# Half-height row tiles, two at a time, for the products of a layer's heads

**Profile.** How to read it: one execution, slowest core, us unless ns; L and a number is a source line. 1 busy time by engine, 2 the same in 40 slices (tenths; PEclk the granted TensorE clock), 3 DMA queues, 4 the chain that set the end, 5 groups by cost and what they waited for, 6 DMA issues and landing times. The chain is left out here.

```text
span 1264.9 us, 19412 instructions
## 1 busy us (share of the span) xinstructions
PE 1022.2 (81%) x5497; PEld 672.8 (53%) x5504; DVE 878.5 (69%) x1698; ACT 682.7 (54%) x1150; POOL 259.7 (21%) x290
## 2 busy tenths in 40 slices
PE   1899999990773667058999999999999999999880
PEld 0688877880321445023446656566566665665560
DVE  5578888886795797166786686766867668675326
ACT  4455555552784673005656665666656666556422
POOL 3114444452230554230000010000100001000013
PEclk9999999995896788558999999999999999999985
DMA  6533333320100022222222222222222122210007
GB/s 201 189 106 106 105 105 105 105 88 9 33 28 10 18 87 93 98 82 80 81 76 80 62 72 65 72 74 66 66 69 69 65 75 66 71 40 19 1 18 236
DMA packets 79695, 97.66 MB, mean 77 GB/s; under 512 B 39328, under 2 KB 60704, under 8 KB 75552
## 3 DMA queue, kind: packets, MB, share of 16 engines
q1 hardware_dynamic: 74208, 91.25, 23.8%
q10 hardware_dynamic: 5440, 5.83, 1.4%
HBM read 66.40 MB, written 30.15 MB: 76 GB/s over the span
## 5 line engine op out<-in xcount | busy, mean ns | idle before, releaser
L1568 DVE TENSOR_REDUCE heads_minus_max<-banks 128x1 f32<-128x512 f32 x512 | 342.3, 687 | 179.0 <-PE banks L1699 176.6
L1490 ACT ACTIVATE heads_prob<-banks 128x512 f32<-128x512 f32 x512 | 293.1, 595 | 194.7 <-PE banks L1687 184.5
L1699 PE MATMUL banks<-heads_k_stack,heads_q_stack 96*128 96x512 f32 x512 | 216.2, 427 | 42.7 <-DMA heads_k_stack<-k_scratch 38.4
L1687 PE MATMUL banks<-heads_q_stack,heads_k_stack 98*128 98x512 f32 x512 | 221.2, 434 | 8.4 <-DMA heads_q_stack<-heads_shift_lo 7.2
L1687 PEld LDWEIGHTS banks<-heads_q_stack,heads_k_stack 98*128 98x128 f32 x512 | 96.8, 189 | 121.4 <-ACT heads_prob L1490 93.1
L1699 PEld LDWEIGHTS banks<-heads_k_stack,heads_q_stack 96*128 96x128 f32 x512 | 100.4, 197 | 74.3 <-DMA heads_k_stack<-k_scratch 39.4
L1712 PE MATMUL banks<-heads_prob,heads_values 128*32 128x512 f32 x1024 | 137.2, 608 | 1.2 <-ACT heads_prob L1490 0.4
L1658 POOL TENSOR_TENSOR heads_var_eps<-heads_mv,heads_eps_c 128x4 f32<-128x4 f32 x8 | 1.6, 199 | 557.6 <-DVE heads_mv L1629 557.6
L1671 PE MATMUL banks<-heads_x_parts,weights 128*128 128x512 f32 x288 | 85.7, 409 | 3.2 <-DVE heads_x_parts L1587 3.2
L1671 PE MATMUL banks<-c_parts,weights 128*128 128x512 f32 x288 | 84.1, 404 | 0.0
L1671 PEld LDWEIGHTS banks<-heads_x_parts,weights 128*128 128x128 f32 x288 | 53.0, 192 | 25.4 <-ACT heads_gate_g L1524 5.9
(11 more groups left out here) (236 smaller groups left out, 1730.0 us busy)
## 6 DMA issues: line engine op xcount, KB each, us to landing
heads_q_stack<-q_scratch SPq DMA_DIRECT2D x64, 256.0 KB
heads_k_stack<-k_scratch SPq DMA_DIRECT2D x64, 256.0 KB
mask_in<-in_mask SPq DMA_DIRECT2D x8, 1024.0 KB, 5.6
k_scratch<-attend_k SPq DMA_DIRECT2D x64, 128.0 KB
v_scratch<-attend_v SPq DMA_DIRECT2D x32, 168.0 KB, 6.1
heads_values<-v_scratch SPq DMA_DIRECT2D x32, 168.0 KB, 12.5
ctx_in<-in_ctxT SPq DMA_DIRECT2D x8, 512.0 KB, 6.4
x<-in_x SPq DMA_DIRECT2D x8, 512.0 KB, 6.1
```

The costliest lines, as they stand in the source:

```text
L1490: nc.scalar.activation(prob[:, kc % 2, head, :], s2[st % 2], ACT.Exp, scale=0.25).then_inc(s["exp_done"], 1)
L1568: nc.vector.tensor_reduce(minus_max[:, ahead // 16 % 2, tile, head:head + 1], s1[st % 2], AX_X, ALU.max, negate=True).then_inc(s["max_done ...
L1687: nc.tensor.matmul(s2[st % 2], k_st[g][0:ROWS, head, kc * P:(kc + 1) * P], q_st[g][0:ROWS, head, :], start=True, stop=True).then_inc(s["s2 ...
L1699: nc.tensor.matmul(s1[st % 2], q_st[g][0:FULL, head, tile * P:(tile + 1) * P], k_st[g][0:FULL, head, :], start=True, stop=True).then_inc(s ...
```

**Timings so far.**

| what | us |
|---|---|
| median of 3 runs (lowest, highest) | 1268.26 (1265.88, 1269.09) |
| the profiled execution: time, span | 1266.7, 1264.9 |
| busy in the span: TensorE, VectorE, ScalarE, GpSimd | 1022.2, 878.5, 682.7, 259.7 |
| first and last Exp of the heads: start, end | 574.4, 1181.3 |
| VectorE waits for the two maxima of GpSimd | 5.6, 4.7 |

**Task.**

```python
# L1 attention, x normalised; S = 512, 16 heads, d = 16
scores = einsum('bhqd,bhkd->bhqk', Q, K) / sqrt(16)
x = x + softmax(scores) @ V (heads side by side) @ W_o.T + b_o
# L1 gates, over t = 8 batches; xt is the normalised x of a batch
ft = sigmoid(xt @ wf.T + c @ uf.T + bf)
it = sigmoid(xt @ wi.T + c @ ui.T + bi)
gt = tanh(xt @ wc.T + c @ uc.T + bc)
c  = ft * c + it * gt
x  = x + tanh(xn @ wo.T + c_final @ uo.T + bo)
# L0 feed-forward: fake-quantised with scale = sigmoid(clip) * max|x| / 127
```

**Change tried.** The stacks of a group of four heads lay at 96 and 98 rows of all partitions, one head beside the other. Now each head uses 48 and 50 rows, two heads in partitions 0 to 63 and two in 64 to 127, and s1 runs 30 steps ahead, so that the two products of a step lie in opposite halves. The long products are cut into an upper and a lower half that go alternately to two banks; after half of a job the halves exchange banks. The bursts, the copies from banks and the places of all jobs move to other steps; the normalised x and the gates have buffers of their own. Products without use ("idle") stand where the gates of earlier batches don't exist yet. The loops over batches are written out. In `quant_scale` the maximum over partitions is a product of ones with a diagonal of the row maxima, and a reduction of its bank on VectorE; the memsets for it move to GpSimd.

```diff
     def on_dve(dve, chain, between=None):
-        nc.vector.tensor_reduce(top, m["row_max"][:, col, 0:B], AX_X, ALU.max).then_inc(top_done, 1)
+        chain.link(nc.vector.tensor_reduce(top, m["row_max"][:, col, 0:B], AX_X, ALU.max))
+        nc.vector.tensor_scalar(diag, m["ident"][:, :], top, None, ALU.mult).then_inc(diag_done, 1)
         if between:
             between()
         dve.wait_ge(exp_done, 1)
         chain.link(nc.vector.tensor_scalar(one_e, e, 1.0, None, ALU.add))
         chain.link(nc.vector.reciprocal(sig, one_e))
-        dve.wait_ge(all_done, 1)
+        dve.wait_ge(all_full, 1)
+        chain.link(nc.vector.tensor_reduce(top_all, bank, AX_X, ALU.max))
         chain.link(nc.vector.tensor_tensor(part, sig, top_all, ALU.mult))
         chain.link(nc.vector.tensor_scalar(m["scales"][:, col, 0:1], part, 1.0 / QMAX, None, ALU.mult))
         chain.link(nc.vector.reciprocal(m["scales"][:, col, 1:2], m["scales"][:, col, 0:1]))
 
-    def on_pool(pool):
-        pool.wait_ge(top_done, 1)
-        nc.gpsimd.partition_all_reduce(top_all, top, P, REDUCE_MAX).then_inc(all_done, 1)
-        pool.wait_ge(all_done, 1)
-
-    return on_act, on_dve, on_pool
+    def on_pe(pe):
+        pe.wait_ge(diag_done, 1)
+        nc.tensor.matmul(bank, ones, diag, start=True, stop=True).then_inc(all_full, 1)
+
+    return on_act, on_dve, on_pe
...
-LEAD = 27
+LEAD = 30
+STRIP = 64
+TERM_ROWS = 3 * DH
+ROWS = TERM_ROWS + 2
+STACK_IN = 8 * 16
+
...
+SHARED = {4: ("T3", 1), 6: ("M1", 0), 10: ("A1", 1), 22: ("M2", 0), 26: ("T0", 0), 31: ("X0", 1), 34: ("X1", 1),
+          38: ("M3", 0), 42: ("T1", 0), 46: ("A0", 0), 52: ("M4", 0), 55: ("T2", 0)}
+
+
+PIECES = {"O": ((1, 16), (1, 18), (1, 19), (1, 20)),
+          "i": ((2, 23), (2, 24), (2, 27), (2, 28), (2, 30), (2, 32), (2, 35), (2, 36)),
+          "g": ((2, 40), (2, 43), (2, 44), (2, 47), (2, 48), (2, 50), (2, 51), (2, 54)),
+          "H": ((1, 58), (1, 59), (1, 60), (1, 62)),
+          "f": ((2, 2), (2, 3), (2, 7), (2, 8), (2, 11), (2, 12))}
+PIECE_AT = {st: (job, n, delta) for job, at in PIECES.items() for n, (delta, st) in enumerate(at)}
+
+
+TAKE_LONG = {13: ("f", 0, 2), 14: ("f", 1, 2), 37: ("i", 0, 2), 38: ("i", 1, 2), 55: ("g", 0, 2), 56: ("g", 1, 2),
+             63: ("H", 0, 1), 0: ("H", 1, 2)}
+BURST = 1
+OUT_AT = 2
+ADD = (21, 22)
+STATS, AGGREGATE, RSTD_AT, NORM = (23, 25), 26, 27, (28, 29)
+UPDATE = (57, 58)
+CUT_ACT = (59, 60)
+CUT_POOL = 60
...
+    def head_of(turn):
+
+        return turn % 4
+
+    def strip(head, rows):
+        return slice(STRIP * (head // 2), STRIP * (head // 2) + rows), head % 2
...
+                for j in range(2):
+                    def flat(st, lo, rows):
+                        return st[g][STRIP * j + lo:STRIP * j + lo + rows, :, :].rearrange("p h s -> p (h s)").bitcast(F32)
+                    q = m["q_scr"][b:b + 1, g, :, :, 2 * j:2 * j + 2].rearrange("o a d n s -> (o a d) (n s)")
+                    k = [m["k_scr"][b:b + 1, g, part, :, 2 * j:2 * j + 2].rearrange("o d n s -> (o d) (n s)")
+                         for part in range(2)]
+                    sp.dma_start(flat(q_st, 0, 2 * DH), q).then_inc(s["stack_in"], 16)
+                    sp.dma_start(flat(q_st, 2 * DH, DH), q[0:DH]).then_inc(s["stack_in"], 16)
+                    sp.dma_start(flat(k_st, 0, 2 * DH), k[0].unsqueeze(0).broadcast_to([2, DH, GH // 2 * S]))\
+                        .then_inc(s["stack_in"], 16)
+                    sp.dma_start(flat(k_st, 2 * DH, DH), k[1]).then_inc(s["stack_in"], 16)
...
+                if st % 16 == OUT_AT and 1 <= group <= NG * B:
...
+            def gate_terms(job, batch, c):
+                wx, wc = {"f": (WF, UF), "i": (WI, UI), "g": (WC, UC)}[job]
+                return [(W[w][:, a, k, c * P:(c + 1) * P], v[:, o, k, :], long_banks[c][:, :])
+                        for w, v in ((wx, x_parts[batch % 2]), (wc, c_parts)) for k in range(KC)
+                        for a, o in TERMS]
+
+            def row_terms(job, c):
+                src, w = (attn_parts, W[WO1]) if job[0] == "O" else (x_parts[job[1] % 2], W[WXO])
+                return [(src[:, a, k, tile * P:(tile + 1) * P], w[:, o, k, :],
+                         long_banks[c][:, (tile - 2 * c) * D:(tile - 2 * c + 1) * D])
+                        for tile in (2 * c, 2 * c + 1) for k in range(KC) for a, o in TERMS]
+
+            def run_piece(job, batch, n):
+                pieces = len(PIECES[job])
+                at = done(LONG_ORDER, (job, batch))
+                lists = [gate_terms(job, batch, c) if job in "fig" else row_terms((job, batch), c) for c in range(KC)]
+                size = 2 * len(lists[0]) // pieces
+                second = n >= pieces // 2
+                if n == 0:
+                    wait(pe, s["long_free"], 2 * (at - 1))
+                    if job == "O":
+                        pe.wait_ge(s["shared_free"], done(SHARED_ORDER, ("A1", batch)))
+                    if job == "H":
+                        pe.wait_ge(s["shared_free"], done(SHARED_ORDER, ("X1", batch)))
+                if job == "f" and n == 1:
+                    pe.wait_ge(s["state_lo"], KC * (batch + 1))
+                if n == pieces // 2:
+                    pe.wait_ge(s["half_full"], 2 * at)
+                from_ = size * (n - pieces // 2 * second)
+                for i in range(from_, from_ + size):
+                    for j in range(2):
+                        c = 1 - j if second else j
+                        rows = slice(STRIP * j, STRIP * (j + 1))
+                        stationary, moving, to = lists[c][i]
+                        last = nc.tensor.matmul(to, stationary[rows], moving[rows], start=(not second and i == 0),
+                                                stop=(second and i == len(lists[c]) - 1))
+                        if i == len(lists[c]) - 1:
+                            last.then_inc(long_full[c] if second else s["half_full"], 1)
+
+            def idle_products(count):
+
+                for _ in range(count):
+                    for j in range(2):
+                        rows = slice(STRIP * j, STRIP * (j + 1))
+                        nc.tensor.matmul(long_banks[j][:, :], W[WF][rows, 0, 0, 0:P],
+                                         W[WI][rows, 0].rearrange("p k d -> p (k d)"), start=True, stop=True)
+
+            idle_products(FIRST_IDLE)
+            for st, b in timeline():
...
-                    nc.tensor.matmul(s2[st % 2], k_st[g][0:ROWS, head, kc * P:(kc + 1) * P], q_st[g][0:ROWS, head, :],
+                    at, slot = strip(head, ROWS)
+                    nc.tensor.matmul(s2[st % 2], k_st[g][at, slot, kc * P:(kc + 1) * P], q_st[g][at, slot, :],
                                      start=True, stop=True).then_inc(s["s2_full"], 1)
...
-                    nc.tensor.matmul(s1[st % 2], q_st[g][0:FULL, head, tile * P:(tile + 1) * P], k_st[g][0:FULL, head, :],
+                    at, slot = strip(head, TERM_ROWS)
+                    nc.tensor.matmul(s1[st % 2], q_st[g][at, slot, tile * P:(tile + 1) * P], k_st[g][at, slot, :],
                                      start=True, stop=True).then_inc(s["s1_full"], 1)
...
-                if st % 4 == 0 and not (isinstance(b, int) and (n < 4 or n > STEPS * B)):
-
-                    before = (st - 4) % STEPS
+                if st % 4 == BURST and 4 <= n - BURST <= STEPS * B:
+
+                    before = (st - BURST - 4) % STEPS
                     g, kc = before // 16, before % 16 // 4
-                    pe.wait_ge(s["exp_done"], n)
+                    pe.wait_ge(s["exp_done"], n - BURST)
...
+                piece = long_piece(st, b)
+                if piece:
+                    run_piece(*piece)
+                elif b == -1 or st in PIECE_AT and (b, st) < (1, 57):
+                    if (b, st) > FIRST_LONG:
+                        pe.wait_ge(s["long_free"], 2 * done(LONG_ORDER, ("O", 0)))
+                    idle_products(1)
```

More of the change, by code:

```diff
@@ L775, with quant_scale @@
 WO1, WF, UF, WI, UI, WC, UC, WXO, UCO = range(9)
-def quant_scale(m, sb, which):
+def quant_scale(m, sb, which, ones, diag):
     nc, A, sem = m["nc"], m["A"], m["sem"]
-    exp_done, top_done, all_done = (sem(f"{which}_{k}") for k in ("exp_done", "top_done", "all_done"))
+    exp_done, diag_done, all_full = (sem(f"{which}_{k}") for k in ("exp_done", "diag_done", "all_full"))
     work = sb(f"{which}_work", [P, 8])
@@ L1188, in _ @@
         def _(pool):
-            on_pool(pool)
+            nc.gpsimd.memset(ones[:, :], 1.0).then_inc(s["ones_of_pool"], 1)
             pool.wait_ge(s["bo_in"], 16)
@@ new lines, with timeline @@
+PIECES = {"O": ((1, 16), (1, 18), (1, 19), (1, 20)),
[4 rows of a table added]
+PIECE_AT = {st: (job, n, delta) for job, at in PIECES.items() for n, (delta, st) in enumerate(at)}
[8 more added lines that the diff above has]
+CUT_POOL = 60
+def timeline():
+    return [(st, b) for b in range(-1, B + 2) for st in range(STEPS) if b >= 0 or st >= STEPS - LEAD]
```

(179 more changed lines are left out.)

304 lines of the change are left out of this document (88 added, 216 removed).

**Estimate beforehand.** The prediction took TensorE to set the pace in the heads, with VectorE nearly the limit after the change. Its terms summed as 1268 - 82 - 7 + 6 = 1185 us, range 1130 to 1255 us.

**After the run.** The edit saved 2.8% of the run time.

| | us |
|---|---|
| median after, 4 runs (lowest, highest) | 1231.64 (1230.36, 1233.25) |
| median before, 4 runs in the same series | 1267.07 |
| ratio, 95% interval | 0.9721 (0.97 to 0.9742) |
| span of the profiled execution, before and after | 1264.9, 1230.2 |
| busy after: TensorE, VectorE, ScalarE, GpSimd | 988.6, 886.1, 677.0, 251.7 |

The kernel is faster by 35 us, less than half of the 83 us forecast. One execution of the kernel in the last experiment ran in a slower state, over 1.5% above that kernel's fastest and at a lower granted clock, and is left out of its times. The span parts into three stretches, bounded by the first and the last exponential of the heads. (The last one before ends at 1184.6; the 1181.3 in the table ahead of the prediction is the end of an earlier one. With the right end a step took 1.19 us, where the prediction worked with 1.18.)

What follows compares the result with a forecast made beforehand.

Steps and rivals of the forecast that it cites:

- Products side by side: Heads: a step's two score products, in opposite array halves, run together; a step loses up to 0.23 us on TensorE.
- long products cut in half: Heads: half-height long products side by side, twice as many for the same columns, are neutral if they overlap.
- The pace between the maxima and TensorE: Heads: VectorE needs 0.87 us a step, nearly the limit; with two banks, 1.02 us a step, saving 82 us.
- Maxima by TensorE: Waits of 5.6 and 4.7 us in the table: maxima taken by TensorE save most of them, 7 us.
- What moved behind the last head: After the last head: gates of two batches now lie there and show their latencies, adding 6 us.
- TensorE's own work: Heads: if the score products go side by side, 0.95 us a step are left on TensorE.

Runs made afterwards that it cites:

- the last experiment: Score products for the maxima placed 28 steps ahead in place of 30, both in the same array half, against the changed kernel: 1291.43 us.

**Why the prediction was wrong.**

**Products side by side: right.** It was forecast that two score products in opposite halves of the array run at the same time, and that long products cut in half cost the same. They start 0.00 to 0.01 us apart where they had followed each other after 0.23 us, and six half-height products take 0.85 us as three full ones took 0.87. With one edit, the products for the maxima 28 steps ahead in place of 30, so that both lie in the same half, the kernel took 1291.43 us in place of 1231.64, and more than the 1267.07 before the change. The Trainium skill, "TensorEngine Tiling (Array Packing)", section Tiling Modes, says that different tiles can load weights and multiply in parallel; the trace agrees, with the starts named here.

**The pace between the maxima and TensorE: the step that failed.** The prediction took 1.02 us a step for all 512 steps, from VectorE's mean load of 0.87 us a step with two banks between the engines, and so 82 us of gain in the heads; 37.5 came. Undisturbed steps do run at that pace: from 620 to 720 us, where no update stands yet, 97 exponentials make 1.03 us a step. But a mean load says nothing of where the load stands: the change had put the whole update of the recurrent state, two runs of three operations of 0.69 us each, between three maxima, where before the two halves of the update lay some 30 steps apart. With two banks ahead TensorE waits 1.0 and 2.4 us there, in each of five batches, and behind it its granted clock falls from 2.4 to 1.2 GHz, for 3.6 to 10.4 us in a batch. **This stall is the main cause of the missed gain, and it cost the heads 33.2 of the 44.5 us that were missing there:** with the six operations set apart, a maximum between each two, and GpSimd held back, the clock was 1.00 from 620 to 1120 us, the stretch of the heads' exponentials took 539.5 us in place of 572.7 (610.2 before the change), which is 71 us of the 82 forecast, and the kernel took 1196.51 us in place of 1231.64. The two shares of the stall are read from rows: 17.4 us of waits, and 19 us of lower clock (a granted clock of 0.95, 0.93, 0.98 and 0.95 in the four windows of 100 us from 720 to 1120).

**GpSimd beside VectorE: not in the sum.** GpSimd's subtraction for the first half of the new state ran beside VectorE's multiplication for the second, which took 1.77 us in place of 0.69. With only GpSimd's work moved behind both halves of the update, it took 0.68 us on average, TensorE's longest wait for a maximum fell from 2.4 to 1.3 us, and the kernel took 1220.36 us, so that 11.3 us of the stall were GpSimd's. The Trainium skill, "SBUF — State Buffer", section "SBUF: two separate sides", says that a GpSimd operation that reads SBUF and a VectorE operation with two inputs in SBUF lock each other out for a whole instruction; the trace agrees: 1.77 us against 0.69, and the multiplication ended 0.55 us behind GpSimd's 743.02.

**Maxima by TensorE: right; the start gained more.** The two maxima over the partitions, taken by TensorE in place of GpSimd, were to save 7 us; the heads' phase begins 11.7 us earlier (517.6 in place of 529.3). From the reduction of the row maxima to the scale's reciprocal the first scale took 310.25 - 303.56 = 6.7 us, and now 306.76 - 304.04 = 2.7; the second 397.73 - 390.70 = 7.0, now 386.92 - 384.27 = 2.7: 8.3 us together. Most of the rest is one operation on VectorE, here before and after, that had stood beside GpSimd's memset of 3.51 us (309.67 to 313.18):

```profile
310.29 2.92 DVE L904 TENSOR_SCALAR ffn_up_rstd_s<-rstd,scales 128x32 f32<-128x32 f32 x1
```

```profile
306.79 0.24 DVE L902 TENSOR_SCALAR ffn_up_rstd_s<-rstd,scales 128x32 f32<-128x32 f32 x1
```

The memset is cut in two and lies elsewhere now; no run tested it alone. Another 8.2 us came from the lead-in of the heads, whose first exponential stands 36.9 us behind the phase's begin in place of 45.1; TensorE's clock was 0.50 from 529 to 580 us before, up to and past the first exponential, and was 1.00 from 540 us on after, with the products without use ahead of it. No run separates what these products did of this.

**What moved behind the last head: direction right, size wrong.** 6 us were put back for the gates of two batches, and 22.7 us came. The gates' products on TensorE between the last exponential and the end of the gates, after (L1646) and before (L1671):

```profile
L1646 PE MATMUL banks<-heads_x_parts,weights 64*128 64x512 f32 x144 | 20.4, 410 | 8.7 <-ACT heads_gate_i L1485 2.8 <-ACT last_xwo L1475 2.5 <-DVE x L1555 1.4
L1646 PE MATMUL banks<-c_parts,weights 64*128 64x512 f32 x144 | 19.0, 394 | 0.0
```

```profile
L1671 PE MATMUL banks<-c_parts,weights 128*128 128x512 f32 x48 | 13.2, 409 | 0.0
L1671 PE MATMUL banks<-heads_x_parts,weights 128*128 128x512 f32 x42 | 12.6, 436 | 3.2 <-DVE heads_x_parts L1587 3.2
```

288 half-height gate products are 144 pairs, against 90 full products before: 54 more at (20.4 + 19.0) / 144 = 0.27 us make 15 us. The prediction had counted only the gates' latencies and put their work at nothing. Between the last product of the heads and the next phase's first lie 7.4 us in place of 2.7, which is 5 us more: all six operations of the final update now follow that last product (1187.68 to 1192.58), where before three had stood there, beside output products (from 1223.20 to 1226.20). With the update set apart this gap was 5.5 us. The 15 us are read from the traces; no run tested them.

The terms of the start (13 us better) and the end (17 us worse) nearly cancel, which is luck; what is left of the error is the heads, and most of it the stall. With it removed the exponentials still take 11 us more than the 528 us that the 82 us had meant. From 720 to 1020 us a step then takes 300 / 277 = 1.08 us, with TensorE busy for 97 to 98 of 100 us at full clock and VectorE for 81. That points to TensorE's own work, for which the prediction had 0.95 us a step; no run tests it, and the 11 us stay open.

**What to carry to other kernels.**

When one engine's relief makes another nearly the limit, look at the longest run of operations that stands ahead of the work the first engine waits for, not at the mean load: here VectorE's mean of 73 to 82 us in 100 hid two runs of 2 and 3 us, with two banks to cover them. Put such chores one to a step, and send ahead what has its inputs early. Keep GpSimd's reads of SBUF out of the steps in which VectorE combines two tensors from SBUF, and count a stall of TensorE with the low clock that follows it: here the second was as dear as the first.

**What the runs showed of the hardware.**

- What the granted clock of TensorE does behind the same short stall differs from time to time. In the changed kernel waits of 1.0 and 2.4 us came five times, and some 10 us at half the clock followed three times, 3.6 us twice (a window of 20 us with 0.91, so (1 - 0.91) x 20 x 2). With GpSimd held back the waits were 1.0 and 1.3 us each time, and from nothing (1.00 from 960 to 980 us) to 10 us followed. With no wait for a maximum over 0.7 us the clock stayed at 1.00 from 620 to 1120 us.
- With both score products in one half of the array, the first of them and a half-height long product of the other half started 0.01 us apart (780.36 and 780.37 us), and the second score product, which stands ahead of the long one in the program, only at 780.70: some of the overlap came back by itself. The kernel lost 60 us, where 0.23 us x 512 = 118 us is an estimate for a full loss; how much of the difference this overlap makes was not measured.
- A VectorE operation of 0.24 us took 2.92 us beside a GpSimd memset that took 3.51 us.
